# A bidirectional Mamba block with a tree feed-forward on one core: half the startup moved behind the scans, the softplus rounding term split over ScalarE and VectorE, powers by ln and exp on ScalarE, a new timetable

## The chip, the cores and the metric

One core of one Trainium2 chip. The metric is the device time of one execution in microseconds (us). The kernel before takes 1238.64 us (median of 3 runs, 1236.71 to 1246.06).

## The reference

16 sequences of 192 tokens (64 image patches projected by a matrix, then 128 text tokens that are looked up after a longest-suffix match), 192 features, all float32.

```python
h = concat([patches @ proj_w.T + proj_b + pos_emb, emb[rosa(x_txt)] or 0], axis=1)   # 16 x 192 x 192
u = layernorm(h)
# mamba: 384 inner channels, 16 states, forward and backward direction
xz = layer_norm(u) @ in_proj_w.T;  xh, z = halves of xz
for each direction:                       # backward: on the reversed sequence
    xc = silu(causal_conv1d(xh, conv_w, conv_b))              # 4 taps
    x_dbl = xc @ x_proj_w.T               # dt_r (12), B (16), C (16)
    dt = softplus(dt_r @ dt_proj_w.T + dt_proj_b)
    state: h_t = exp(dt_t * A) * h_(t-1) + dt_t * xc_t * B_t
    y_t = sum over states (h_t * C_t) + xc_t * Dskip;  y = y * silu(z)
m = (out_f + out_b) @ out_proj_w.T + u
r = gelu(layer_norm(m) @ fc1_w.T + fc1_b) @ fc2_w.T + fc2_b + m
h = h + r
# fast feed-forward: 21 logits per token, a walk of 10 steps down a tree by the
# sign of the logits, gelu(logit) summed per node reached, times 21 output rows
result = h + fff(layernorm(h))
```

## The kernel before

The 16 sequences are worked in 8 blocks of two sequences; a block has 6 units (3 chunks of 128 channels, 2 directions), a unit 8 phases of two states each, so that a block has 48 phases and the whole kernel 384. In each phase TensorE fills a bank with dt\*x\*B (`fill`), ScalarE makes the decays by two exps (`decays`), VectorE runs the scan over 768 elements, GpSimd multiplies the result by C (`product`), and TensorE sums it over the states by matmuls with the identity (`reduce`), LAG phases later. Everything else (projections, convolution, softplus, layer norms, feed-forward of the block before, the tree walk) is placed into these phases by the timetables PRE and POST, which say in which phase TensorE makes a product in bank 6 or 7 and in which one it is taken out. Each engine runs its list strictly in this order and waits on counting semaphores. The softplus is max(x,0) + ln(1+e), with e = exp(-|x|), and subtracts the rounding lost in 1+e. Ahead of the first phase the text matching, the gather of ids and embedding rows by indirect DMA, the image projection and the whole preparation of block 0 run by themselves; behind the last one the feed-forward of the last block does.

Of the kernel before, what the change touches and what calls it, by code (L numbers as in the profile page):

```python
# [17 lines left out]
PER = 2  # L18
# [19 lines left out]
AHEAD, LAG = 4, 3  # L38
# [3 lines left out]

PRE = {
# [4 lines left out]
}  # L48
POST = {
# [5 lines left out]
}  # L55

EXP_AFTER = 3
LN_AFTER = 3
SOFT_AFTER = (5, 6, 7, 8)
STATS_AT = 31  # L60
POWER_AT = 34
NORMALISE_AT = 39
ROWS_AT = 10
BIAS_AT = 10
RESID_AT = 13
GELU_AT = 23
SILU_AT = 23
WALK_AT = (40, 41, 42)
NORM0_AT = (12, 12, 14)
NORM1_AT = (28, 29, 30)  # L70


NEXT = ("X1a", "X1b", "H0", "H1", "H2", "XP", "BTF", "Z0", "D0", "D1", "U0")
BEFORE = ("Y2", "OUTP0", "OUTP1", "NORM_T0", "NORM_T1", "FC1_0", "FC1_1", "FC1_2", "FC2_0", "FC2_1", "FFF_T0", "FFF_T1",
          "LOGITS", "COEF_T", "FFF_OUT0", "FFF_OUT1")
BY_DVE = ("H0", "H1", "H2", "BTB", "BTF", "Y0", "Y1", "Y2", "OUTP0", "OUTP1", "FC2_0", "FC2_1", "FFF_OUT0", "FFF_OUT1")
# [41 lines left out]

EXPS, LNS, SOFTS = softs((EXP_AFTER,)), softs((LN_AFTER,)), softs(SOFT_AFTER)


def build(nc, A, out):
    ctx = ExitStack()
    with ctx:
# [3 lines left out]
        def sem(name):  # L128
# [18 lines left out]
        mhalf = sb("mhalf", [128, 2, TILES])  # L147
# [15 lines left out]
        one_e = sb("one_e", [128, 2, COLS])  # L163
# [20 lines left out]
        pad = sb("pad", [128, 1])  # L184
        pst = sb("pst", [128, TILES, 6])
# [23 lines left out]
        eq, run = (hflat[:, i * 2048:(i + 1) * 2048] for i in range(2))  # L209
        cflat = crep[:, :, :].rearrange("p a b -> p (a b)")  # L210
# [15 lines left out]
            "txt_loaded", "img_loaded", "w_loaded", "keyT_ready", "rosa_idx", "ids_lo", "ids_hi", "emb_lo", "emb_hi",  # L226
            "text_masked", "img_ready", "img_taken", "consts_set", "key_ready", "exp_a", "a_ready", "diag_ready", "pro",
            "filled", "scanned", "zeros_set", "decay_ready", "prodd", "reduced", "y_taken",
            "pre_full", "pre_free", "post_full", "post_free", "dt_ready",
            "soft_e", "soft_l", "soft_v", "soft_w", "soft_o", "dtu_ready", "mid_ready", "conv_ready", "silu_done", "gate_ready", "c_written", "ln_v", "ln_stats", "ln_p", "ln_rs",  # L230
            "x1_ready", "x1_zero", "hh_u", "res_b", "res_h", "post_v", "post_stats", "post_p", "post_rs", "m_ready", "v_ready",
# [7 lines left out]
        def bank_of(n):  # L239
            return 6 if n in PRE else 7  # L240

# [37 lines left out]

        def cols_of(a, t):  # L280
# [8 lines left out]
        def flat(x):  # L289
            return x.rearrange("p c x -> p (c x)")  # L290

        WLOADS = [(w_in[:, :, :], "w_in"), (w_x[:, :, :], "w_x"), (w_dt[0:XD, :], "w_dt"), (w_dt[64:64 + XD, :], "w_dt"),
                  (w_out[:, :, :], "w_out"),
                  (w_fc1[:, :, :], "w_fc1"), (w_fc2[:, :, :], "w_fc2"), (w_fin[:, :, :], "w_fin"),
                  (w_fout[:, :], "w_fout"), (taps[:, :, :], "taps"), (chan[:, :, :], "chan"),
                  (gains[:, :, :], "gains"), (fc2_bias[:, :], "fc2_bias"), (a_neg[:, :, :, :], "a_log")]
# [4 lines left out]
        def _(sp):  # L301
            xpad = A["x_pad"]
            sp.dma_start(shifted.rearrange("p (b i) -> p b i", b=NSEQ).bitcast(I32),
                         bass.AP(xpad.tensor, 0, [[1, 128], [2 * LTXT, NSEQ], [1, LTXT]])).then_inc(S["txt_loaded"], 16)
            sp.dma_start(plain.rearrange("p (b i) -> p b i", b=NSEQ).bitcast(I32),
                         bass.AP(xpad.tensor, LTXT, [[0, 128], [2 * LTXT, NSEQ], [1, LTXT]])).then_inc(S["txt_loaded"], 16)
            sp.dma_start(jrow, A["c_jrow"]).then_inc(S["txt_loaded"], 16)
            sp.dma_start(ident[:, :], A["c_ident"]).then_inc(S["txt_loaded"], 16)
            sp.dma_start(boff[:, :], A["c_boff"]).then_inc(S["txt_loaded"], 16)
            sp.dma_start(w_tok, A["w_tok"]).then_inc(S["img_loaded"], 16)  # L310
            sp.dma_start(pos, A["pos"]).then_inc(S["img_loaded"], 16)
            sp.dma_start(tok_bias, A["tok_bias"]).then_inc(S["img_loaded"], 16)
            sp.dma_start(patches, A["patches"]).then_inc(S["img_loaded"], 16)
# [46 lines left out]
        def _(pool):  # L360
            g = nc.gpsimd
            g.memset(mhalf[:, :, :], -0.5).then_inc(S["consts_set"], 1)

            pool.wait_ge(S["rosa_idx"], 1)

# [11 lines left out]
            class Steps:  # L377


                def __init__(self, name, base):  # L380
                    self.name, self.n = name, base

                def done(self, ins):
                    self.n += 1
                    ins.then_inc(S[self.name], 1)
                    pool.wait_ge(S[self.name], self.n)

            def ln_power(kk):

                s = Steps("ln_p", 2 * kk)  # L390
                at_least(pool, "ln_stats", kk + 1)
                g.tensor_scalar(ve[:, 0, :], mv1[:, 1, :], EPS, None, ALU.add)
                s.done(g.tensor_scalar(ve[:, 1, :], mv1[:, 1, :], 1.0 + EPS, EPS * EPS, ALU.mult, ALU.add))
                s.done(g.tensor_tensor(rs[:, kk, :, :], ve[:, :, :], mhalf[:, :, :], ALU.pow))
# [3 lines left out]
            def post_power(kk, which):  # L398
                s = Steps("post_p", 4 * kk + 2 * which)
                at_least(pool, "post_stats", 2 * kk + which + 1)  # L400
# [38 lines left out]
            TREE_V = 16  # L439

            def walk(kk, part):
                s = Steps("tree_v", TREE_V * kk + (0, 4, 7)[part])
                reached, coef = tree[:, 0, :, :], tree[:, 1, :, :]

                def level(n0, n1):
                    m = tree[:, 0:1, :, n0:n1].broadcast_to([128, 2, TILES, n1 - n0])
                    for off, go in ((1, go_l), (2, go_r)):
                        ins = g.tensor_tensor(tree[:, :, :, 2 * n0 + off:2 * n1 + off - 1:2], m, go[:, :, :, n0:n1],
                                              ALU.mult)
                    s.done(ins)  # L450

                if part == 0:
                    at_least(pool, *free(kk, "LOGITS"))
                    s.done(g.tensor_scalar(go_r[:, 0, :, :], logit[:, :, :], 0.0, None, ALU.is_gt))
                    g.tensor_tensor(go_r[:, 1, :, :], go_r[:, 0, :, :], act_l[:, :, :], ALU.mult)
                    s.done(g.tensor_scalar(go_l[:, 0, :, :], go_r[:, 0, :, :], -1.0, 1.0, ALU.mult, ALU.add))
                    s.done(g.tensor_tensor(go_l[:, 1, :, :], go_l[:, 0, :, :], act_l[:, :, :], ALU.mult))

                    at_least(pool, *full(kk - 1, "COEF_T"))
                    level(0, 1)  # L460
                elif part == 1:
                    level(1, 3)
                    level(3, 7)
                    level(7, 10)
# [680 lines left out]
```

## Time and profile before

| | before |
|---|---|
| median of 3 runs | 1238.64 us |
| profiled execution, its own time | 1235.38 us |
| its span | 1233.6 us |
| granted TensorE clock, mean | 0.937 of full speed |
| TensorE matmul busy | 1069.9 us (87%) |
| GpSimd busy | 1003.0 us (81%) |
| VectorE busy | 881.1 us (71%) |
| ScalarE busy | 793.0 us (64%) |

The busy times are unions over an engine's instructions, so that matmuls which overlap are counted once. The shares are means over three stages: a startup of about 120 us, the loop over the phases, and about 66 us behind it. In the rows below, PE is TensorE's matmul, DVE VectorE, ACT ScalarE, POOL GpSimd; L with a number is a line of the kernel before.

### The profile page before, as it was taken

What the parts mean: (1) busy time and instruction counts of PE and PEld (TensorE: products, weight loads), DVE (VectorE), ACT (ScalarE), POOL (GpSimd) and SP (SyncE); (2) the same over time, 40 slices, a digit from 0 to 9 for tenths busy, and PEclk for the clock granted to TensorE, in tenths of its full rate; (3) what the DMA queues carried; (4) which work ended last, traced back from release to release, by engine and by line L of the source; (5) the groups of instructions that cost most, each with busy time, mean ns of one, the idle gap of its engine ahead of it and who ended that gap; (6) DMA issues with size and microseconds to landing.
All of it is one profiled execution on the core that took longest, in us unless ns stands there. A gap on an engine that the chain in (4) does not pass through costs nothing.

```text
span 1233.6 us, 24547 instructions
## 1 busy us (share of the span) xinstructions
PE 1069.9 (87%) x9544; PEld 594.7 (48%) x9544; DVE 881.1 (71%) x886; ACT 793.0 (64%) x1523; POOL 1003.0 (81%) x909
## 2 busy tenths in 40 slices
PE   1404899999899989999999999999999999999853
PEld 1301454555555555555555555555555455555432
DVE  6213688887887878787878887787878777778501
ACT  0003777767977687677876787669767776678321
POOL 0560798998899889988999989988998899999802
PEclk9755898999999999999999999999999999999966
DMA  7020211111102030302021110203030202020000
GB/s 220 13 38 2 103 64 41 68 38 37 68 16 100 2 104 3 113 1 91 16 74 40 63 41 28 88 2 103 3 114 1 103 3 88 27 90 14 11 1 10
DMA packets 32189, 63.04 MB, mean 51 GB/s; under 512 B 6429, under 2 KB 14730, under 8 KB 31946
## 3 DMA queue, kind: packets, MB, share of 16 engines
q1 hardware_dynamic: 30794, 59.89, 14.9%
q0 software_dynamic: 1280, 1.58, 0.9%
q8 instruction: 76, 1.25, 0.4%
q14 instruction: 39, 0.32, 0.1%
HBM read 58.71 MB, written 2.75 MB: 50 GB/s over the span
## 4 chain that ended last, share of the span: by engine, by line
PE 51%; POOL 23%; ACT 10%; DVE 7%; issue 6%; DMA 1%; SPq 1%; ACTq 0%; POOLq 0%; DVEq 0%
PE ps L850 16%; PE ps L836 15%; POOL hring L491 13%; PE ps L782 4%; PE ps L741 3%; PE ps L802 3%; ACT decay L657 3%; PE ps L770 3%; DVE hring L1012 2%; PE ps L736 2%; PE ps L751 2%; PE ps L720 1%; DVE xc L1001 1%; POOL tok L367 1%; PE ps L757 1%
## 5 line engine op out<-in xcount | busy, mean ns | idle before, releaser
L1012 DVE TENSOR_TENSOR_SCAN hring<-decay,ps 128x768 f32<-128x768 f32 x384 | 658.8, 1744 | 143.1 <-PE ps L836 141.6
L491 POOL TENSOR_TENSOR hring<-hring,crep 128x768 f32<-128x768 f32 x384 | 692.4, 1820 | 54.8 <-DVE hring L1012 52.8
L657 ACT ACTIVATE decay<-dt,a_neg 128x382 f32<-128x382 f32 x768 | 414.2, 605 | 0.6 <-DVE hring L1012 0.3
L836 PE MATMUL ps<-diagB,dtuT 64*128 64x128 f32 x4608 | 378.2, 292 | 18.1 <-DVE hring L1012 17.3
L836 PEld LDWEIGHTS ps<-diagB,dtuT 64*128 64x128 f32 x4608 | 302.7, 189 | 176.4 <-issue 109.3
L850 PE MATMUL ps<-hring,ident 64*64 64x384 f32 x3072 | 338.8, 511 | 7.8 <-ACT yhalf L670 3.1
L850 PEld LDWEIGHTS ps<-hring,ident 64*64 64x64 f32 x3072 | 82.7, 132 | 63.8 <-POOL hring L491 10.3
L1037 DVE TENSOR_TENSOR hh<-ps,hh 128x384 f32<-128x384 f32 (+1 forms) x48 | 21.8, 454 | 102.9 <-PE ps L782 70.0
L741 PE MATMUL ps<-x1T,w_in 96*128 96x396 f32 x96 | 48.2, 593 | 38.0 <-DVE xc L1001 37.1
L670 ACT ACTIVATE yhalf<-ps 128x384 f32<-128x384 f32 x96 | 41.7, 486 | 59.7 <-PE ps L850 59.2
L413 POOL TENSOR_TENSOR one_e<-one_e,dtu 128x384 f32<-128x384 f32 x48 | 48.2, 1004 | 38.3 <-ACT one_e L645 38.3
L978 DVE TENSOR_TENSOR diagB<-mask,ps 128x1024 f32<-128x1024 f32 x48 | 56.4, 1205 | 10.6 <-PE ps L763 10.6
L770 PE MATMUL ps<-yhalf,mask 128*64 128x384 f32 x192 | 61.5, 513 | 1.1 <-ACT yhalf L670 1.1
L557 ACT ACTIVATE dt<-ps,chan 128x384 f32<-128x384 f32 x48 | 27.7, 577 | 51.4 <-PE ps L751 51.0
L589 ACT ACTIVATE mid<-ps,chan,taps 128x384 f32<-128x384 f32 x24 | 16.0, 666 | 60.2 <-PE ps L741 60.2
L1001 DVE SCALAR_TENSOR_TENSOR xc<-ps,taps,xc 128x384 f32<-128x384 f32 x96 | 53.3, 605 | 0.0
L751 PE MATMUL ps<-xdbl,w_dt 44*128 44x384 f32 x96 | 47.6, 579 | 6.2 <-ACT xdbl L550 5.4
L741 PEld LDWEIGHTS ps<-x1T,w_in 96*128 96x128 f32 x96 | 16.0, 205 | 67.8 <-DVE xc L1001 39.5
L416 POOL TENSOR_TENSOR log_e<-log_e,one_e 128x384 f32<-128x384 f32 x48 | 48.2, 1005 | 0.2
L419 POOL TENSOR_TENSOR dt<-dt,log_e 128x384 f32<-128x384 f32 x48 | 48.1, 1002 | 0.2
L423 POOL TENSOR_TENSOR dtu<-dt,xc 128x384 f32<-128x384 f32 x48 | 48.1, 1002 | 0.1
L802 PE MATMUL ps<-pT,w_fc 96*128 96x384 f32 x96 | 42.0, 552 | 6.9 <-ACT gl L571 6.0
(120 smaller groups left out, 1049.8 us busy)
## 6 DMA issues: line engine op xcount, KB each, us to landing
crep<-c_rows SPq DMA_DIRECT2D x128, 384.0 KB, 3.6
decay<-in_x_pad SPq DMA_DIRECT2D x2, 1024.0 KB, 7.4
crep<-in_patches SPq DMA_DIRECT2D x1, 2048.0 KB, 9.7
out<-hh SPq DMA_DIRECT2D x16, 96.0 KB, 2.5
c_rows<-xdbl SPq DMA_DIRECT2D x64, 6.0 KB
out<-hh SPq DMA_DIRECT2D x16, 48.0 KB, 2.4
w_in<-in_w_in SPq DMA_DIRECT2D x1, 576.0 KB
w_fc<-in_w_fc SPq DMA_DIRECT2D x2, 288.0 KB
```

The source lines that it names most:

```text
L491: g.tensor_tensor(h, h, crep[:, i, :], ALU.mult).then_inc(S["prodd"], 1)
L657: ins = a(dst[:, :, n, 0:L - 1], src, ACT.Exp, scale=a_neg[:, dr, c, 2 * i + n:2 * i + n + 1])
L741: ins = mm(ps[:, bank, 0:PER * WIDE], w_in[:, part, c * 128:(c + 1) * 128], x1T[:, k % 2, part, :], start=(part == 0), stop=(part == 1))
L751: ins = mm(out, w_dt[dt_rows(dr), c * 128:(c + 1) * 128], natural(xdbl[dt_rows(dr), k % 2, :]), start=True, stop=True, tile_position=(64 * ...
L770: ins = mm(ps[part * 64:part * 64 + 64, bank, 0:COLS], mask[:, :], yhalf[:, y, part, :], start=(j == 0), stop=(j == 1), tile_position=(0, ...
L782: ins = mm(ps[rows, 7, col:col + width], x[:, at:at + rows.stop - rows.start], w, start=(i == 0), stop=(i == len(terms) - 1), tile_positio ...
L802: ins = mm(post_bank, w_fc1[:, part, c * 128:(c + 1) * 128], pT[:, part, :], start=(part == 0), stop=(part == 1))
L836: ins = mm(bank[:, :, p, :], dtuT[rows, (UNITS * k + u) % 2, p, :], diagB[rows, dr, p, 2 * i * SPAN:(2 * i + 2) * SPAN], start=True, stop= ...
L850: ins = mm(ps[odd * 64:odd * 64 + 64, 4 + h, 0:COLS], lhs[rows, rows], rhs(odd)[rows], start=start, stop=stop, tile_position=(h * 64, odd ...
L978: ins = v.tensor_tensor(diagB[:, dr, p, :].rearrange("p (n t) -> p n t", t=SPAN), mask[:, :].rearrange("p (a t) -> p a t", a=1).broadcast_ ...
L1001: ins = v.scalar_tensor_tensor(dst, x[:, :, at:at + L], taps[:, c, TAPS - 1 - s:TAPS - s], padded(mid[:, :]) if s == 1 else dst, ALU.mult, ...
L1012: v.tensor_tensor_scan(hring[:, Q % HRING, :][:, way], decay[:, Q % DECAYS, dr:dr + PHASE][:, way], filled[:, way], 0.0, ALU.mult, ALU.add ...
```

## The change

The startup is split: text matching, ids and embedding rows, and images of the first two blocks (4 sequences) go first; the weights that block 0 needs first come next; the other images are projected after the H products of block 0, and the other 12 embedding gathers are issued by GpSimd one in every second phase of block 0 instead of ahead of all phases (their 12 id lookups stay ahead). For block 0 the three H products have banks of their own. In the softplus ScalarE writes 1+e to bank 6 or 7 (uses W0 to W5 of the timetable), VectorE makes the lost rounding (1+e)-1-e from there in one instruction, and GpSimd has three 128x384 operations for each unit instead of four. The powers of -0.5 of the layer norms go from GpSimd to ScalarE as exp(-0.5 ln). The order of matmuls in Y0 to Y2 and in the third tile of each token product alternates between the two 64-column halves of TensorE instead of doing one half after the other. `reduce` runs 4 phases behind instead of 3. In the last block the feed-forward's products use the scan's banks too, a Gelu table is loaded ahead of time, and the tree walk goes to VectorE. All places in the timetables are new.

```diff
@@ -35,45 +35,50 @@
...
-AHEAD, LAG = 4, 3
+AHEAD, LAG = 4, 4
...
-    "FC1_1": ((17, 17), 18), "FC1_2": ((19, 21), 23), "FC2_0": ((26, 26), 27), "FC2_1": ((27,), 28),
...
+    "FC1_1": ((18, 18), 20), "FC1_2": ((20, 22), 24), "FC2_0": ((24, 25), 27), "FC2_1": ((29,), 30),
...
-EXP_AFTER = 3
-LN_AFTER = 3
-SOFT_AFTER = (5, 6, 7, 8)
-STATS_AT = 31
...
 WALK_AT = (40, 41, 42)
...
+        def bank_at(k, n):
+            return LAST.get(n, bank_of(n)) if k == BLOCKS - 1 else bank_of(n)
+
+        def conv_bank(k, c):
+
+            return 6 if k else (6, 2, 1)[c]
...
+
+            text(0, FIRST, "txt_lo")
+            for dst, name in ((jrow, "c_jrow"), (ident[:, :], "c_ident"), (boff[:, :], "c_boff")):
+                sp.dma_start(dst, A[name]).then_inc(S["txt_lo"], 16)
+            for dst, name in ((w_tok, "w_tok"), (pos, "pos"), (tok_bias, "tok_bias")):
+                sp.dma_start(dst, A[name]).then_inc(S["img_lo"], 16)
+            images(0, 2, "img_lo")
+            text(FIRST, NSEQ, "txt_hi")
+
+            sp.wait_ge(S["ids_lo"], 16 * FIRST)
+            for dst, name in WFIRST:
+                sp.dma_start(dst, A[name]).then_inc(S["w_first"], 16)
+            images(2, BLOCKS, "img_hi")
             for dst, name in WLOADS:
...
+                at_least(pool, "post_p", 2 * kk + which + 1)
 
                 at_least(pool, ("v_ready", "m_ready")[which], kk + which)
-                s.done(g.tensor_scalar(pve[:, :], pmv[:, 1, :], EPS, None, ALU.add))
-                s.done(g.tensor_tensor(prs[:, :], pve[:, :], mhalf[:, 0, :], ALU.pow))
                 g.tensor_tensor(pnb[:, :], prs[:, :], pnegm[:, :], ALU.mult).then_inc(S["post_rs"], 1)
 
             def soft(k, j, step):
 
                 U, dr, c = UNITS * k + j, j // CH, j % CH
-                e, w, ln, x = dtu[:, U % 2, :], one_e[:, U % 2, :], log_e[:, U % 2, :], dt[:, U % 3, :]
+                e, ln, x = dtu[:, U % 2, :], log_e[:, U % 2, :], dt[:, U % 3, :]
                 if step == 0:
                     at_least(pool, "soft_l", U + 1)
-                    g.tensor_tensor(w, w, e, ALU.subtract).then_inc(S["soft_v"], 1)
+                    at_least(pool, *free(k, f"W{j}"))
+                    g.tensor_tensor(ln, ln, lost[:, U % 2, :], ALU.subtract).then_inc(S["soft_w"], 1)
                 elif step == 1:
-                    pool.wait_ge(S["soft_v"], U + 1)
-                    g.tensor_tensor(ln, ln, w, ALU.subtract).then_inc(S["soft_w"], 1)
-                elif step == 2:
                     pool.wait_ge(S["soft_w"], U + 1)
                     g.tensor_tensor(x, x, ln, ALU.add).then_inc(S["dt_ready"], 1)
...
             for b in range(FIRST, NSEQ):
                 ids(b)
-            pool.wait_ge(S["ids_hi"], 16 * (NSEQ - FIRST))
-            for b in range(FIRST, NSEQ):
-                rows(b)
             for k in range(-1, BLOCKS + 1):
                 for q in range(PHASES):
                     if 0 < k * PHASES + q <= BLOCKS * PHASES:
                     for j, step, ahead in SOFTS.get(q, ()):
                         if 0 <= k + ahead < BLOCKS:
                             soft(k + ahead, j, step)
-                    if q == POWER_AT and 0 < k + 2 < BLOCKS:
-                        ln_power(k + 2)
+                    if k == 0 and q in ROWS_HI:
+                        if q == ROWS_HI[0]:
+                            pool.wait_ge(S["ids_hi"], 16 * (NSEQ - FIRST))
+                        rows(FIRST + ROWS_HI.index(q))
+                    if q == POWER_AT and 1 < k + 2 < BLOCKS:
+                        ln_offsets(k + 2)
...
+            def ln_factors(kk):
+
+                at_least(act, "ln_stats", kk + 1)
+                a(ve[:, 0, :], mv1[:, 1, :], ACT.Ln, bias=eps[:, 0:1])
+                a(ve[:, 1, :], mv1[:, 1, :], ACT.Ln, scale=1.0 + EPS, bias=eps[:, 1:2]).then_inc(S["ln_e"], 1)
+                act.wait_ge(S["ln_e"], kk + 1)
+                a(rs[:, kk, :, :], ve[:, :, :], ACT.Exp, scale=-0.5).then_inc(S["ln_p"], 1)
+
+            def post_factors(kk, which):
+                n = 2 * kk + which
+                at_least(act, "post_stats", n + 1)
+                a(pve[:, :], pmv[:, 1, :], ACT.Ln, bias=eps[:, 0:1]).then_inc(S["post_e"], 1)
+                act.wait_ge(S["post_e"], n + 1)
+                a(prs[:, :], pve[:, :], ACT.Exp, scale=-0.5).then_inc(S["post_p"], 1)
 
...
                 at_least(act, "dt_ready", U - 1)
-                w, e = one_e[:, U % 2, :], dtu[:, U % 2, :]
-                a(w, e, ACT.Identity, bias=1.0).then_inc(S["soft_o"], 1)
-                a(log_e[:, U % 2, :], e, ACT.Ln, bias=1.0)
-                act.wait_ge(S["soft_o"], U + 1)
-                a(w, w, ACT.Identity, bias=-1.0).then_inc(S["soft_l"], 1)
+                e = dtu[:, U % 2, :]
+                n = f"W{j}"
+                at_least(act, "pre_free" if n in PRE else "post_free", before(k, n))
+                a(ps[:, bank_of(n), 0:COLS], e, ACT.Identity, bias=1.0).then_inc(S[full(k, n)[0]], 1)
+                a(log_e[:, U % 2, :], e, ACT.Ln, bias=1.0).then_inc(S["soft_l"], 1)
 
...
+                bank = bank_at(k, n)
                 out = ps[:, bank, 0:COLS]
-                if part == 0:
+                if n[0] == "H":
+                    bank = conv_bank(k, int(n[1]))
+                    if bank < 6 and part == 0:
...
+                        for h in range(2):
+                            ins = mm(ps[h * 64:h * 64 + 64, bank, 0:COLS], mask[:, :], yhalf[:, y, h, :],
+                                     start=(j == 0), stop=(j == 1), tile_position=(0, h * 64))
                 else:
                     ins = behind(k, n, part)
                 if part == len((PRE if n in PRE else POST)[n][0]) - 1:
                     ins.then_inc(S["pre_full" if n in PRE else "post_full"], 1)
 
-            def by_token(col, width, t, terms, stride=L):
-                for b in range(1 if t < PER else PER):
-                    rows, at = (slice(0, 128), t * stride + LIMG) if t < PER else \
-                        (slice(b * LIMG, (b + 1) * LIMG), b * stride)
-                    for i, (x, w) in enumerate(terms):
-                        ins = mm(ps[rows, 7, col:col + width], x[:, at:at + rows.stop - rows.start], w,
...
+            def by_token(bank, col, width, t, terms, stride=L):
+                for i, (x, w) in enumerate(terms):
+                    for b in range(1 if t < PER else PER):
+                        rows, at = (slice(0, 128), t * stride + LIMG) if t < PER else \
+                            (slice(b * LIMG, (b + 1) * LIMG), b * stride)
+                        ins = mm(ps[rows, bank, col:col + width], x[:, at:at + rows.stop - rows.start], w,
                                  start=(i == 0), stop=(i == len(terms) - 1), tile_position=(0, rows.start))
                 return ins
...
+            pe.wait_ge(S["img_lo"], 4 * 16)
+            images(0, 2)
+            keys(FIRST, NSEQ, "key_hi")
+            pe.wait_ge(S["w_first"], 16 * len(WFIRST))
             for k in range(-1, BLOCKS + 1):
...
+            def soft_lost(k, j):
+
+                U = UNITS * k + j
+                n = f"W{j}"
+                at_least(dve, *full(k, n))
+
+                at_least(dve, "soft_w", U - 1)
+                v.scalar_tensor_tensor(lost[:, U % 2, :], ps[:, bank_of(n), 0:COLS], -1.0, dtu[:, U % 2, :], ALU.add,
+                                       ALU.subtract).then_inc(is_free(n), 1)
...
+                                    dve.wait_ge(S["img_taken"], BLOCKS)
                         elif n in ("BTB", "BTF"):
...
+                    if k == 0 and q == MASK_HI:
+                        dve.wait_ge(S["emb_hi"], 16 * (NSEQ - FIRST))
...
                         stats(k + 2)
+                    if k == BLOCKS and q in WALK_AT:
+                        walk(dve, k - 1, WALK_AT.index(q))
...
```

(Left out: the rest of the timetables, the tree walk, whose operations are the same, the setting up of buffers and semaphores, and the same split in VectorE's and TensorE's part of the startup.)

## Rows read from the trace of the kernel before

**Rows 1.** The chain of waits, 0 to 120 us (start, length, what)

```profile
15.54 4.43 DVE hring L918
25.64 3.90 DVE decay L925
...
53.80 1.10 POOL tok L367
...
84.89 3.56 DMA h<-in_emb,tok
...
108.90 1.28 ACT L624
```

**Rows 2.** Busy time by stretch (length, PE, PEld, DVE, ACT, POOL, clock, DMA)

```profile
410.00:555.00 145.00, 140.06 (x1321) 77.85 (x1313) 117.24 (x121) 108.44 (x212) 129.95 (x118) 1.00 0.15 47
```

**Rows 3.** PE in order of time at the end of the loop; a GpSimd group

```profile
1169.55 2.76 PE L770 MATMUL ps<-yhalf,mask 128*64 128x384 f32 x8 [1.08 <-ACT yhalf L670]
...
1177.59 1.57 PE L782 MATMUL ps<-w_out,yz 128*64 128x192 f32 x12 [0.65 <-DVE hh L1037]
L413 POOL TENSOR_TENSOR one_e<-one_e,dtu 128x384 f32<-128x384 f32 x48 | 48.2, 1004 | 38.3 <-ACT one_e L645 38.3
```

More of the change, by code:

```diff
@@ L37 @@
 DECAYS, HRING = 6, 6
-AHEAD, LAG = 4, 3
+AHEAD, LAG = 4, 4
 WIDE = L + 2 * MARGIN
 PRE = {
[4 rows of a table removed]
[5 rows of a table added]
 }
 POST = {
[5 rows of a table removed]
-}
-EXP_AFTER = 3
-LN_AFTER = 3
-SOFT_AFTER = (5, 6, 7, 8)
-STATS_AT = 31
[5 rows of a table added]
+}
+EXP_AFTER = 2
+SOFT_AFTER = (5, 6, 6)
+STATS_AT = 33
 POWER_AT = 34
[L62 to L67, printed above, removed]
+NORMALISE_AT = 42
+ROWS_AT = 9
+RESID_AT = 22
+GELU_AT = 24
+SILU_AT = 25
 WALK_AT = (40, 41, 42)
-NORM0_AT = (12, 12, 14)
-NORM1_AT = (28, 29, 30)
-NEXT = ("X1a", "X1b", "H0", "H1", "H2", "XP", "BTF", "Z0", "D0", "D1", "U0")
+NORM0_AT = (13, 14, 15)
+NORM1_AT = (30, 30, 32)
+BIAS_AT = 8
+NEXT = ("X1a", "X1b", "H0", "H1", "H2", "XP", "BTF", "Z0", "D0", "D1", "U0", "W0", "W1")
 BEFORE = ("Y2", "OUTP0", "OUTP1", "NORM_T0", "NORM_T1", "FC1_0", "FC1_1", "FC1_2", "FC2_0", "FC2_1", "FFF_T0", "FFF_T1",
           "LOGITS", "COEF_T", "FFF_OUT0", "FFF_OUT1")
-BY_DVE = ("H0", "H1", "H2", "BTB", "BTF", "Y0", "Y1", "Y2", "OUTP0", "OUTP1", "FC2_0", "FC2_1", "FFF_OUT0", "FFF_OUT1")
+BY_DVE = ("W0", "W1", "W2", "W3", "W4", "W5", "H0", "H1", "H2", "BTB", "BTF", "Y0", "Y1", "Y2", "OUTP0", "OUTP1", "FC2_0", "FC2_1", "FFF_OUT0", "FFF_OUT1")
+ROWS_HI, MASK_HI = tuple(range(1, 25, 2)), 28
 def off(name):
@@ L278, in by_part, with walk, step, level @@
             return x.rearrange("p (b j t) -> p b j t", b=PER, t=SPAN)
+        TREE_V = 16
+        def walk(eng, kk, part):
+            done = TREE_V * kk + (0, 4, 7)[part]
+            reached, coef = tree[:, 0, :, :], tree[:, 1, :, :]
+            def step(ins):
+                nonlocal done
+                done += 1
+                ins.then_inc(S["tree_v"], 1)
+                eng.wait_ge(S["tree_v"], done)
+            def level(n0, n1):
+                m = tree[:, 0:1, :, n0:n1].broadcast_to([128, 2, TILES, n1 - n0])
+                for off, go in ((1, go_l), (2, go_r)):
+                    ins = eng.tensor_tensor(tree[:, :, :, 2 * n0 + off:2 * n1 + off - 1:2], m, go[:, :, :, n0:n1],
+                                          ALU.mult)
+                step(ins)
+            if part == 0:
+                at_least(eng, *free(kk, "LOGITS"))
+                step(eng.tensor_scalar(go_r[:, 0, :, :], logit[:, :, :], 0.0, None, ALU.is_gt))
+                eng.tensor_tensor(go_r[:, 1, :, :], go_r[:, 0, :, :], act_l[:, :, :], ALU.mult)
+                step(eng.tensor_scalar(go_l[:, 0, :, :], go_r[:, 0, :, :], -1.0, 1.0, ALU.mult, ALU.add))
+                step(eng.tensor_tensor(go_l[:, 1, :, :], go_l[:, 0, :, :], act_l[:, :, :], ALU.mult))
+                at_least(eng, *full(kk - 1, "COEF_T"))
+                level(0, 1)
+            elif part == 1:
+                level(1, 3)
+                level(3, 7)
+                level(7, 10)
+            else:
+                add = lambda x, y: eng.tensor_tensor(x, x, y, ALU.add)
+                part = go_l[:, 0, :, 10:12]
+                eng.tensor_tensor(part, reached[:, :, 10:12], reached[:, :, 12:14], ALU.add)
+                step(add(reached[:, :, 20:21], reached[:, :, 14:15]))
+                step(add(part[:, :, 0:1], part[:, :, 1:2]))
+                step(add(reached[:, :, 20:21], part[:, :, 0:1]))
+                x = go_r[:, 0, :, :]
+                step(eng.tensor_tensor(x[:, :, 10:21], reached[:, :, 10:21], act_l[:, :, 10:21], ALU.mult))
+                step(add(x[:, :, 10:15], x[:, :, 15:20]))
+                add(x[:, :, 14:15], x[:, :, 20:21])
+                step(add(x[:, :, 10:12], x[:, :, 12:14]))
+                eng.tensor_scalar(x[:, :, 20:21], act_l[:, :, 20:21], 5.0, None, ALU.mult)
+                step(add(x[:, :, 10:11], x[:, :, 11:12]))
+                step(add(x[:, :, 10:11], x[:, :, 14:15]))
+                step(add(coef[:, :, 20:21], x[:, :, 10:11]))
+                add(coef[:, :, 20:21], x[:, :, 20:21]).then_inc(S["coef_ready"], 1)
@@ L302, in _, with text, images @@
             xpad = A["x_pad"]
[L303 to L313, printed above, removed]
+            def text(b0, b1, done):
+                for dst, at, step in ((shifted, 0, 1), (plain, LTXT, 0)):
+                    sp.dma_start(dst.rearrange("p (b i) -> p b i", b=NSEQ)[:, b0:b1, :].bitcast(I32),
+                                 bass.AP(xpad.tensor, 2 * LTXT * b0 + at, [[step, 128], [2 * LTXT, b1 - b0], [1, LTXT]]))\
+                        .then_inc(S[done], 16)
+            def images(k0, k1, done):
+                sp.dma_start(patches[:, :, k0 * 128:k1 * 128], A["patches"][:, :, k0 * 128:k1 * 128]).then_inc(S[done], 16)
+            text(0, FIRST, "txt_lo")
[9 more added lines that the diff above has]
+            images(2, BLOCKS, "img_hi")
             for dst, name in WLOADS:
@@ L522, in _ @@
                             add_rows(k - 1)
-                        if q in WALK_AT:
-                            walk(k - 1, WALK_AT.index(q))
+                        if q in WALK_AT and k < BLOCKS:
+                            walk(pool, k - 1, WALK_AT.index(q))
         @block.scalar
@@ L565, in take @@
                     half = int(n[-1])
-                    a(pT[:, half, :], post_bank[0:HALF, :], ACT.Identity, scale=gains[:, 2, half:half + 1],
+                    a(pT[:, half, :], src[0:HALF, :], ACT.Identity, scale=gains[:, 2, half:half + 1],
                       bias=gains[:, 3, half:half + 1]).then_inc(done, 1)
+                    if half and k == BLOCKS - 1:
+                        nc.scalar.preload_act_table_set("gelu_and_others")
                 elif n[:3] == "FC1":
@@ L697, in _ @@
                             soft_exp(k + ahead, j)
-                    for j, _, ahead in LNS.get(q, ()):
-                        if 0 <= k + ahead < BLOCKS:
-                            soft_log(k + ahead, j)
+                    for n, _ in PRE_PE.get(q, []) + POST_PE.get(q, []):
+                        if n[0] == "W" and there(k, n):
+                            soft_log(k + off(n), int(n[1]))
                     if k > 0:
@@ L706, in _ @@
                         for which, at in enumerate((NORM0_AT, NORM1_AT)):
+                            if q == at[1]:
+                                post_factors(k - 1, which)
                             if q == at[2]:
@@ L710, in _ @@
                         silu(k)
-                    if q == NORMALISE_AT and 0 < k + 2 < BLOCKS:
+                    if k == -1 and q == PRE["H1"][1][0]:
+                        normalise(1)
+                    if q == POWER_AT and 1 < k + 2 < BLOCKS:
+                        ln_factors(k + 2)
+                    if q == NORMALISE_AT and 1 < k + 2 < BLOCKS:
                         normalise(k + 2)
@@ L862, in reduce, with keys, images @@
                     .then_inc(S["reduced"], 1)
[L864 to L880 removed]
+            def keys(b0, b1, ready):
+                pe.wait_ge(S[ready], 1)
+                for b in range(b0, b1):
+                    ins = nc.tensor.transpose(ps[:, b // 4, b % 4 * 128:(b % 4 + 1) * 128],
+                                              run[:, b * 128:(b + 1) * 128], ident[:, :])
+                ins.then_inc(S["keyT_ready"], 1)
+            def images(k0, k1):
+                for k in range(k0, k1):
+                    if k >= 2:
+                        pe.wait_ge(S["img_taken"], k - 1)
+                    for f in range(FK):
+                        ins = mm(ps[:, 4 + k % 2, 0:DIM], patches[:, f, k * 128:(k + 1) * 128], w_tok[:, f, :],
+                                 start=(f == 0), stop=(f == FK - 1))
+                    ins.then_inc(S["img_ready"], 1)
+            pe.wait_ge(S["txt_lo"], 5 * 16)
+            keys(0, FIRST, "key_lo")
+            pe.wait_ge(S["img_lo"], 4 * 16)
+            images(0, 2)
+            keys(FIRST, NSEQ, "key_hi")
+            pe.wait_ge(S["w_first"], 16 * len(WFIRST))
             for k in range(-1, BLOCKS + 1):
@@ L883, in _ @@
                     Q = k * PHASES + q
+                    if k == -1 and q == PRE["XP"][0][0]:
+                        pe.wait_ge(S["img_hi"], 16)
+                        images(2, BLOCKS)
+                        pe.wait_ge(S["w_loaded"], 16 * len(WLOADS))
                     if Q == -1:
                         pe.wait_ge(S["img_taken"], BLOCKS)
-                        pe.wait_ge(S["rosa_idx"], 1)
+                    if Q == -1:
+                        pe.wait_ge(S["diag_ready"], 1)
                     if 0 <= Q + 1 < BLOCKS * PHASES:
@@ L891, in _ @@
                     for n, part in PRE_PE.get(q, []) + POST_PE.get(q, []):
-                        if there(k, n):
+                        if n[0] != "W" and there(k, n):
                             project(k + off(n), n, part)
@@ new lines, in images @@
+            def images(k0, k1):
+                for k in range(k0, k1):
+                    dve.wait_ge(S["img_ready"], k + 1)
+                    v.tensor_tensor(tile(k, 2), ps[:, 4 + k % 2, 0:DIM], pos, ALU.add).then_inc(S["img_taken"], 1)
+            once.done(v.memset(ones, 1.0))
+            keys(0, FIRST, "txt_lo", 5 * 16, "key_lo")
+            v.tensor_tensor(mask[:, :], ident[:, 0:SPAN], ident[:, SPAN:128], ALU.add)
+            longest(0, FIRST, 1, "rosa_lo")
+            dve.wait_ge(S["img_lo"], 4 * 16)
@@ L928, in _ @@
+            once.done(v.tensor_tensor(pos, pos, tok_bias, ALU.add))
+            images(0, 2)
+            keys(FIRST, NSEQ, "txt_hi", 2 * 16, "key_hi")
+            dve.wait_ge(S["key_hi"], 1)
+            v.memset(decay[:, :, 0:PHASE + 1:L], 0.0).then_inc(S["zeros_set"], 1)
+            dve.wait_ge(S["w_first"], 16 * len(WFIRST))
             v.tensor_scalar(a_neg[:, :, :, :], a_neg[:, :, :, :], 80.0, None, ALU.min).then_inc(S["exp_a"], 1)
@@ L1073, in _ @@
                                 conv(kk, int(n[1]), op)
+                            if k == -1 and i == 1 and n != "H0":
+                                images(2 if n == "H1" else 4, 4 if n == "H1" else BLOCKS)
+                                if n == "H2":
+                                    dve.wait_ge(S["img_taken"], BLOCKS)
                         elif n in ("BTB", "BTF"):
```

222 lines of the change are left out of this document (81 added, 141 removed), and 17 rows, old and new, of tables (POST, PRE).

## The prediction

> Three stages change, and I price each by itself.
>
> Startup. Before, the chain runs through VectorE passes over all 16 sequences, then through GpSimd's id and row gathers for the last twelve, from 53.80 us to the landing at 88.45 us; block 0's convolutions and its Silu table load at 108.90 us stand behind that [rows 1]. The change takes those 35 us off the chain, though the other images' matmuls now sit between block 0's convolutions (about 5 us back), and it shortens the 4.43 and 3.90 us passes by working on a quarter first (some 10 us with their neighbours). The twelve row gathers, about 1 us each, return on GpSimd in block 0, which has little slack. Sum: 40 us saved.
>
> Loop. PE is busy 140.06 of 145 us at clock 1.00, GpSimd 129.95 and VectorE 117.24 [rows 2]; a block takes about 131 us. So PE bounds it, and GpSimd's 6 us a block less for the softplus and some 3 for the powers [rows 3] give little alone; they end waits. What counts is that the Y product's eight matmuls, 2.76 us one after another on one column half, now alternate halves and may overlap, 1.2 us less for each of 24; the third tile's 1.57 us shrinks too [rows 3]. That is 4 to 5 us a block. VectorE gains six operations of some 0.6 us, which it can hold. With one more phase of lag, I take 35 us for the loop, of which the new timetable may lose half.
>
> End. The last block's products in banks of their own, the Gelu table loaded early, quicker powers and a walk on VectorE: 8 us.
>
> The sum is 1239 - 83 = 1156 us. The strongest way to be slower: the new uses of banks 6 and 7 chain ScalarE, VectorE and PE, and stall PE by 2 us in each of the 48 units, 96 us more, for a time of about 1250 us with the overlap gained nowhere. I see little of that, as PE has only 3% idle time to begin with and the places are spread.
>
> I predict 1157 us, with a range of 1122 to 1190; faster by over 1% 0.95, within 1% 0.03, slower 0.02.

## The result and the profile after

| | before | after |
|---|---|---|
| median | 1237.68 us (4 runs, 1236.71 to 1246.06) | 1166.51 us (4 runs, 1163.35 to 1167.25) |
| ratio after to before | | 0.9406, 95% interval 0.9361 to 0.9451 |
| span of the profiled execution | 1233.6 us | 1161.6 us |
| granted TensorE clock, mean | 0.937 | 0.950 |

The change is faster by 71 us. The page's first part, for the kernel after (busy time, share of the span, instructions):

```profile
span 1161.6 us, 24616 instructions
PE 1045.8 (90%) x9544; PEld 580.5 (50%) x9544; DVE 912.9 (79%) x970; ACT 799.5 (69%) x1542; POOL 924.9 (80%) x779
```

The first and the last of the 384 scans cut both spans into the same three stages. The summary of the scan's line, before and after (the first and last start stand behind the durations):

```profile
L1012 DVE TENSOR_TENSOR_SCAN hring<-decay,ps x384: 1719/1752/1755, 129.7 to 1160.5; 128x768 f32<-128x768 f32 x192
```

```profile
L1100 DVE TENSOR_TENSOR_SCAN hring<-decay,ps x384: 1721/1745/1756, 79.6 to 1105.0; 128x768 f32<-128x768 f32 x192
```

| stage | before | after | difference |
|---|---|---|---|
| startup, to the first scan | 129.7 us | 79.6 us | -50.1 |
| loop, first to last scan | 1030.8 us | 1025.4 us | -5.4 |
| end, from the last scan | 73.1 us | 56.6 us | -16.5 |

So seven tenths of the gain is startup, and the loop, which is 88% of the span, gives almost nothing. The chain of waits in the startup, after (start, length, what); it answers to [rows 1]:

```profile
7.89 1.23 DVE hring L990
9.15 0.70 DVE decay L992
...
28.18 7.81 DMA h<-in_emb,tok
...
49.54 2.73 DVE xc L1079 x5
...
60.13 1.28 ACT L659
```

The text scan over a quarter of the sequences takes 1.23 us instead of 4.43, the twelve late gathers are no longer on the chain, and the Silu table load comes at 60.13 us instead of 108.90. The row of 0.70 us is the text pass behind it, 2.29 us before. The other long row of [rows 1], 3.90 us at 25.64, has no counterpart in this chain. It was not a pass over the text but the filling of the whole `decay` buffer with zeros (first row below, before). The changed kernel zeroes only the 30 places a partition that need it (second row, after):

```profile
L925 DVE MEMSET decay<- x1: 3903/3903/3903, 25.6 to 25.6; 128x4614 f32 x1
```

```profile
24.65 0.08 DVE L1021 MEMSET decay<- 128x30 f32 x1
```

Now the blocks, in busy time by stretch with the columns of [rows 2]. First, after: the third block of the eight, and block 0.

```profile
338.50:468.70 130.20, 126.34 (x1189) 68.96 (x1190) 109.82 (x113) 98.70 (x192) 112.00 (x97) 0.99 0.16 52
79.60:206.90 127.30, 111.99 (x1044) 61.07 (x1046) 111.31 (x102) 86.72 (x170) 113.83 (x79) 0.91 0.22 65
```

The same two blocks before:

```profile
382.50:515.00 132.50, 127.56 (x1187) 70.41 (x1187) 106.62 (x106) 98.66 (x190) 121.47 (x110) 1.00 0.16 52
129.70:249.00 119.30, 111.71 (x1050) 60.07 (x1051) 100.50 (x82) 89.90 (x178) 110.57 (x77) 0.95 0.18 64
```

From scan to scan, the six middle blocks took 133.5, 132.5, 132.5, 133.0, 133.0 and 132.6 us before and 131.6, 130.2, 130.1, 130.2, 130.1 and 131.3 after: 13.6 us less. Block 0 took 8.0 us more, the last block 0.1 more. Within rounding, that makes the 5.4 us. GpSimd's busy time in a middle block fell from about 121.5 to 112.0 us, VectorE's rose from 106.6 to 109.8, and TensorE's fell by no more than 1.2, from 127.6 to 126.3, though its own group for Y shrank. The Y products as a group, before and after (busy us in all, mean ns of one):

```profile
L770 PE MATMUL ps<-yhalf,mask 128*64 128x384 f32 x192 | 61.5, 513 | 1.1 <-ACT yhalf L670 1.1
```

```profile
L821 PE MATMUL ps<-yhalf,mask 128*64 128x384 f32 x192 | 36.3, 499 | 1.1 <-ACT yhalf L705 1.1
```

The same 192 matmuls, each of about the same mean duration (513 and 499 ns), cover 36.3 instead of 61.5 us: more of them run at the same time. TensorE in order of time at the end, after, answers to [rows 3] (in brackets, TensorE's idle time before the row and what ended it):

```profile
1113.56 1.51 PE L821 MATMUL ps<-yhalf,mask 128*64 128x384 f32 x8 [1.08 <-ACT yhalf L705]
1115.82 3.31 PE L833 MATMUL ps<-w_out,yz 128*128 128x192 f32 x24 [0.74 <-DVE yz L1109]
1123.44 1.49 PE L765 MATMUL ps<-ident,yz 128*96 128x128 f32 x6 [4.31 <-ACT yz L650]
1125.78 6.23 PE L857 MATMUL ps<-pT,w_fc 96*128 96x384 f32 x12 [0.85 <-ACT pT L583]
1133.97 3.31 PE L833 MATMUL ps<-w_fc,gl 128*128 128x192 f32 x24 [1.96 <-ACT gl L710]
```

### The profile page after: what moved, and what is told of

Same layout as the page of the kernel before. It is cut to its first block, busy times and chain, and to the rows that moved or that the text cites. A ratio compares the mean times of both kernels' runs of the same rounds, so it can differ in the third digit from the quotient of the medians.

```text
span 1161.6 us, 24616 instructions
## 1 busy us (share of the span) xinstructions
PE 1045.8 (90%) x9544; PEld 580.5 (50%) x9544; DVE 912.9 (79%) x970; ACT 799.5 (69%) x1542; POOL 924.9 (80%) x779
## 4 chain that ended last, share of the span: by engine, by line
PE 56%; POOL 14%; ACT 10%; issue 9%; DVE 8%; DMA 1%; SPq 0%; ACTq 0%; DVEq 0%; POOLq 0%
PE ps L905 18%; PE ps L891 18%; POOL hring L505 10%; DVE hring L1100 4%; PE ps L821 3%; PE ps L786 3%; PE ps L833 2%; PE ps L801 2%; PE ps L857 2%; PE ps L791 2%; ACT decay L692 2%; PE ps L765 2%; PE ps L796 2%; DVE diagB L1056 2%; DVE xc L1079 1%
## 5 line engine op out<-in xcount | busy, mean ns | idle before, releaser
L891 PEld LDWEIGHTS ps<-diagB,dtuT 64*128 64x128 f32 x4608 | 298.9, 191 | 179.7 <-issue 91.8
L891 PE MATMUL ps<-diagB,dtuT 64*128 64x128 f32 x4608 | 373.3, 294 | 17.0 <-DVE hring L1100 15.7
L476 POOL TENSOR_TENSOR log_e<-log_e,lost 128x384 f32<-128x384 f32 x48 | 48.1, 1001 | 33.0 <-DVE lost L1090 33.0
L786 PE MATMUL ps<-x1T,w_in 96*128 96x384 f32 x96 | 43.4, 536 | 0.0
L490 POOL TENSOR_TENSOR h<-h,fc_bias 128x576 f32<-128x576 f32 x8 | 11.3, 1412 | 37.9 <-ACT hh L643 37.9
L857 PE MATMUL ps<-pT,w_fc 96*128 96x384 f32 x96 | 39.5, 528 | 0.8 <-ACT pT L583 0.8
L1079 DVE SCALAR_TENSOR_TENSOR xc<-ps,taps,mid 128x384 f32<-128x384 f32 x48 | 27.2, 608 | 15.2 <-ACT mid L609 13.2
```

Source lines behind the costliest of these rows:

```text
L476: g.tensor_tensor(ln, ln, lost[:, U % 2, :], ALU.subtract).then_inc(S["soft_w"], 1)
L786: ins = mm(out, w_in[:, part, e * 128:(e + 1) * 128], padded(x1T[:, k % 2, part, :])[:, :, MARGIN:MARGIN + L], start=(part == 0), stop=(pa ...
L857: ins = mm(out, w_fc1[:, part, c * 128:(c + 1) * 128], pT[:, part, :], start=(part == 0), stop=(part == 1))
L891: ins = mm(bank[:, :, p, :], dtuT[rows, (UNITS * k + u) % 2, p, :], diagB[rows, dr, p, 2 * i * SPAN:(2 * i + 2) * SPAN], start=True, stop= ...
L1079: ins = v.scalar_tensor_tensor(dst, x[:, :, at:at + L], taps[:, c, TAPS - 1 - s:TAPS - s], padded(mid[:, :]) if s == 1 else dst, ALU.mult, ...
```

## Why block 0 became slower

VectorE, GpSimd and TensorE in order of time, after, in the second half of block 0:

```profile
153.47 8.86 DVE L1030 TENSOR_SCALAR h<-h,flag 128x192 f32<-128x192 f32 x12
162.36 1.75 DVE L1100 TENSOR_TENSOR_SCAN hring<-decay,ps 128x768 f32<-128x768 f32 x1
```

```profile
149.03 10.66 POOL L505 TENSOR_TENSOR hring<-hring,crep 128x768 f32<-128x768 f32 x6
```

```profile
164.17 1.65 PE L891 MATMUL ps<-diagB,dtuT 64*128 64x128 f32 x12 [5.23 <-DVE hring L1100]
```

```profile
L1030 DVE TENSOR_SCALAR h<-h,flag x16: 308/310/6339, 36.0 to 162.0; 128x192 f32<-128x192 f32 x16
```

The twelve masks of the late text rows should take at most 12 times 0.31 us. The first of them is recorded with 6.34 us, from 153.47 to 159.81 us, and GpSimd's uninterrupted row of six products ends at 159.69 us. The next scan starts at 162.36 us, and TensorE has waited 5.23 us for it before its next product. In two more runs with the same order of work there, which are told below (one bank for the last block, and the filled gap), the first mask is recorded with 6.33 and 7.89 us, and each ends with a row of GpSimd products. Their twelve masks:

```profile
153.88 8.85 DVE L1030 TENSOR_SCALAR h<-h,flag 128x192 f32<-128x192 f32 x12
```

```profile
149.37 10.41 DVE L1036 TENSOR_SCALAR h<-h,flag 128x192 f32<-128x192 f32 x12
```

The Trainium skill, in "SBUF — State Buffer", section "Who interferes with whom", says that `tensor_scalar` can run in a mode that uses the pair of ports which VectorE shares with GpSimd, and that whoever issues first then has the pair for its whole instruction and the other is blocked. The short `tensor_scalar` instructions of the later blocks agree with this. Nineteen of them in the changed kernel's trace are recorded with 0.4 to 1.2 us instead of 0.17, and each ends within 0.05 us of the end of the one GpSimd instruction that was running when it began. Two rows, VectorE and GpSimd:

```profile
244.84 1.20 DVE L1138 TENSOR_SCALAR pnegm<-pmv 128x3 f32<-128x3 f32 x1
```

```profile
242.41 5.37 POOL L505 TENSOR_TENSOR hring<-hring,crep 128x768 f32<-128x768 f32 x3
```

Here GpSimd's row goes on to 247.78 us, and VectorE is through at 246.04. So a row of GpSimd products does not as a rule keep VectorE out for longer than one of them. There is one more exception, in the kernel that has the new order of matmuls alone: a 128x3 `tensor_scalar` with 3.57 us beside three GpSimd instructions in a row. Why the mask waited until the fourth product had ended stays open. One run, told below, put the gathers and the mask ahead of the phases; no run moved the mask alone.

## The experiments

**Only the order of matmuls (Y0 to Y2 and the third tile), on the kernel before.** In Y0 to Y2 both halves now come in the later one of the two phases that they had.

```diff
-    "Y0": ((37, 39), 40), ... "Y1": ((44, 46), 47),   "Y2": ((5, 5), 6)
+    "Y0": ((39,), 40), ... "Y1": ((46,), 47),   "Y2": ((5,), 6)
-    ins = mm(ps[part * 64:part * 64 + 64, bank, 0:COLS], mask[:, :], yhalf[:, y, part, :],
-             start=(j == 0), stop=(j == 1), tile_position=(0, part * 64))
+    for h in range(2):
+        ins = mm(ps[h * 64:h * 64 + 64, bank, 0:COLS], mask[:, :], yhalf[:, y, h, :],
+                 start=(j == 0), stop=(j == 1), tile_position=(0, h * 64))
```

(and `by_token` with its two loops exchanged, as in the change)

> The kernel before with only the order of matmuls in Y0 to Y2 and in the third tile of the token products changed (alternating column halves). Theory of the prediction: TensorE bounds the loop, so the 25 us that the Y group lost between the two traces (61.5 to 36.3 us busy) come off nearly whole: loop 1031 us from first to last scan falls to about 1003, total about 1209. Rival: other waits end last in most phases, TensorE's saved time turns into idle time: total 1228 to 1236, TensorE's idle time in a middle block grows from 4.9 us by about 2.

Measured: 1236.08 us, ratio to before 0.998 (0.9938 to 1.0022). Busy time by stretch, the third block:

```profile
383.40:516.10 132.70, 128.33 (x1187) 70.85 (x1185) 106.53 (x107) 98.65 (x190) 121.46 (x111) 0.96 0.17 52
```

The order alone is worth nothing that can be told from zero. Its loop, from the first to the last scan, is even 4.6 us longer than before (1035.4 against 1030.8), and its end 3.5 us shorter (69.6 against 73.1). And the time is not idle time, as the rival had it: TensorE is busy for 128.33 us, not less than before (127.56). What changed is the granted clock, 0.96 in this block and 1.00 in the same block before. In this block it stands at half speed, 1.2 GHz, for 3.4 us from 451.2 and for 6.8 us from 488.7 us, the first right behind a gap of 1.76 us:

```profile
451.00 1.54 PE L837 MATMUL ps<-diagB,dtuT 64*128 64x128 f32 x12 [1.76 <-DVE hring L1013]
```

The gap alone does not decide it: the kernel before has it in all six middle blocks too, and only the last three of these show a fall behind it, of 3.4 us each. Over the six middle blocks the clock is at half speed for 10 us before and for 58 us with the new order.

**The same, and one 128x384 operation less for GpSimd in each unit.** This kernel leaves the rounding that is lost in 1+e out of its result; ScalarE and VectorE do the same work as before.

```diff
                 if step == 0:
-                    at_least(pool, "soft_l", U + 1)
-                    g.tensor_tensor(w, w, e, ALU.subtract).then_inc(S["soft_v"], 1)
+                    return
                 elif step == 1:
-                    pool.wait_ge(S["soft_v"], U + 1)
+                    at_least(pool, "soft_l", U + 1)
...
-                a(w, w, ACT.Identity, bias=-1.0).then_inc(S["soft_l"], 1)
+                a(w, w, ACT.Identity, scale=0.0).then_inc(S["soft_l"], 1)
```

> The same, and GpSimd leaves out its first softplus operation (the third ScalarE pass writes 0 instead, so the rounding term is left out of the result; all other work stays). Where TensorE bounds the loop, 48 us less of GpSimd work change under 5 us against the order alone. Rival: GpSimd's products (17.6% of the chain of waits in the middle blocks of before) bound it together with TensorE: 15 us or more below the order alone, and then the order pays only together with it.

Measured: 1222.32 us, ratio 0.9875 (0.9797 to 0.9953), so 14 us under the order alone, about what the rival named; the two intervals just overlap. Two neighbouring blocks of this run, by stretch:

```profile
512.90:643.10 130.20, 123.99 (x1189) 68.82 (x1187) 105.92 (x107) 98.61 (x190) 113.91 (x103) 1.00 0.15 49
643.10:775.80 132.70, 128.37 (x1189) 70.83 (x1187) 106.00 (x106) 98.61 (x190) 117.67 (x105) 0.96 0.17 55
```

The same instructions of TensorE, once with the clock at 1.00 and once at 0.96: TensorE is busy for 123.99 or for 128.37 us, and the block takes 130.20 or 132.70. The order's real saving on TensorE is thus 3.6 us a block (127.56 to 123.99), and a fall of the clock takes 4.4 us of TensorE time and 2.5 us of the block back. Two of the six middle blocks of this run are without a fall, in the run with the order alone none. A middle block with the falls takes 132.7 us or more here, no less than with the order alone; most of the rest of the 14 us is in the first and the last block. The run does not say what the lighter GpSimd gives without the new order: no run did that alone.

**The 12 late gathers and their mask back ahead of the phases, on the kernel after.**

```diff
             for b in range(FIRST, NSEQ):
                 ids(b)
+            pool.wait_ge(S["ids_hi"], 16 * (NSEQ - FIRST))
+            for b in range(FIRST, NSEQ):
+                rows(b)
...
+            dve.wait_ge(S["emb_hi"], 16 * (NSEQ - FIRST))
+            mask_text(FIRST, NSEQ)
+            dve.wait_ge(S["text_masked"], 2)
             for k in range(-1, BLOCKS + 1):
```

> The changed kernel with the 12 late embedding gathers and their mask put back ahead of all phases. If the gathers are the main cause of the startup's 50 us: first scan from 79.6 to about 110 us (+30), block 0 from 127.3 back to about 119 us (-8), total +22, about 1189 us. Rival: the startup became short by the split of text, images and weights and by the banks of the H products: first scan moves by under 10 us, total about 1170.

Measured: 1187.98 us in one run, a span of 1186.2 us.

```profile
L1099 DVE TENSOR_TENSOR_SCAN hring<-decay,ps x384: 1718/1744/1756, 108.4 to 1126.7; 128x768 f32<-128x768 f32 x192
```

The first scan starts 28.8 us later than in the changed kernel, about as expected, and block 0 is 5.9 us shorter (121.4 us, expected 119). So the late gathers are the main cause of the startup's gain, and net of block 0 and the rest they are worth 21.5 us of the total. No mask is recorded with more than 0.32 us here. The loop takes 1018.3 us, 12.5 less than before: so much do the other changes give in it.

The other 21.3 us of the startup's 50.1 (129.7 to 108.4) can be split in this trace, at the landing of the last embedding row:

```profile
71.49 3.52 DMA h<-in_emb,tok
```

It lands at 75.0 us, before it was 88.45. So 13.4 us are won ahead of it, by the text that is worked in parts and the smaller filling with zeros, and 7.9 us behind it, by what the change does to the images, the weights and the banks of the H products, which no run separated.

**The last block's feed-forward in one bank, on the kernel after.**

```diff
-        LAST = {"OUTP1": 0, "NORM_T1": 1, "FC1_1": 2, "FC1_2": 3, "FC2_1": 0, "FFF_T1": 1, "FFF_OUT1": 2}
+        LAST = {}
```

> The changed kernel with the last block's feed-forward in bank 7 alone. If the banks of their own are the main part of the 16.5 us that the end lost: from last scan to end 56.6 goes to about 64 us (FC1's three products 6.2 to about 10 us, the rest by the gaps between pairs), total about 1174. Rival: the end is shorter by the overlap of matmuls, the walk on VectorE and the powers: under 3 us more.

Measured: 1174.03 us in one run; span 1172.2 us, from the last scan (1105.5 us) to the end 66.7 us, 10.1 more than in the changed kernel. TensorE in order of time:

```profile
1128.04 2.90 PE L857 MATMUL ps<-pT,w_fc 96*128 96x384 f32 x4 [0.85 <-ACT pT L583]
1131.60 2.93 PE L857 MATMUL ps<-pT,w_fc 96*128 96x384 f32 x4 [0.67 <-ACT gl L590]
1135.20 2.93 PE L857 MATMUL ps<-pT,w_fc 96*128 96x384 f32 x4 [0.67 <-ACT gl L590]
```

These three pieces, with a wait for ScalarE between them, span 10.1 us; with banks of their own they are one piece of 6.23 us. Of the other 6.4 us of the end's 16.5, the order of matmuls alone gave 3.5 on the kernel before. That leaves some 3 us for the powers, the Gelu table and the walk on VectorE together.

**Filling TensorE's gaps, on the kernel with the order alone.**

```diff
+            def filler(n):
+                for _ in range(n):
+                    mm(ps[:, 4, 400:512], ident[:, :], ident[:, 0:112], start=False, stop=False)
...
+                    if 0 < k < BLOCKS and q == 24:
+                        filler(5)
...
+                            if n == "LOGITS" and k < BLOCKS:
+                                filler(2)
```

> The kernel with the order of matmuls alone, plus useless matmuls in TensorE's idle gaps: five 128x112 products at the top of phase 24 (a gap of 1.76 us in the trace) and two ahead of the logits (0.72 us), in blocks 1 to 7, into free columns of the accumulator bank. Theory of the clock: in the order-alone kernel the granted clock is at half speed for 10.2 us in most blocks after these gaps, and blocks with that take 132.7 us where blocks without it take 130.2 in the run with less GpSimd work; with the gaps filled the clock stays at 1.00, a block takes about 130.3 us, total about 1221 (more work, less time). Rival: the clock costs nothing on the path, a block stays at 132.7 us, total 1236 or more.

Measured: 1231.95 us, ratio 0.9917 (0.9887 to 0.9947), with the kernel before at 1241.06 us beside it. That is less than the theory's 15 us under the order alone, whose ratio of 0.998 has an interval that overlaps this one. The falls of the clock in phases 24 to 41 are gone, but most blocks keep their length. The third block by stretch, and TensorE in order of time near its end:

```profile
380.00:513.00 133.00, 127.43 (x1201) 71.33 (x1202) 106.49 (x106) 98.77 (x190) 122.58 (x111) 0.99 0.16 53
```

```profile
500.15 0.88 PE L855 MATMUL ps<-hring,ident 64*64 64x384 f32 x8
502.82 0.49 PE L817 MATMUL ps<-ident,tree 128*21 128x128 f32 x3 [1.79 <-POOL tree L466]
```

At the scan of phase 45 the block is 1.3 us ahead of the same place before (120.07 against 121.41 us from its start). Then TensorE waits 1.79 us for GpSimd's tree walk, and the lead is gone. Five of the six middle blocks have this wait, and in three of them the clock falls right behind it. The two that have the wait and no fall still take 132.8 and 131.7 us; the one without the wait takes 130.45. So the clock theory is half right: with the clock kept up, GpSimd ends last next, and the block does not become much shorter.

**Filling the gap in the changed kernel.**

```diff
+                            if n == "D5" and 0 < k < BLOCKS:
+                                filler(5)
```

> The changed kernel with five such useless matmuls ahead of D5 (a gap of 1.75 us in the trace, after which the clock is at half speed for 3.4 us in each middle block), in blocks 1 to 7. Theory of the clock: the middle blocks go from 130.1 to about 129 us, total about 1160 against 1166.5. Rival: the changed kernel's blocks are bound at 130.1 us by something else, and the filler changes nothing or costs its own time, total 1166 to 1172.

Measured: 1167.46 us, ratio 0.9407 (0.9342 to 0.9471), the same as without. The fifth block by stretch, and TensorE behind the filled gap (the last row is the same place in the changed kernel):

```profile
598.00:728.10 130.10, 125.99 (x1197) 69.22 (x1193) 109.73 (x112) 98.72 (x192) 111.85 (x97) 1.00 0.15 53
```

```profile
678.86 0.88 PE L909 MATMUL ps<-hring,ident 64*64 64x384 f32 x8 [1.90 <-ACT yhalf L705]
```

```profile
679.58 0.88 PE L905 MATMUL ps<-hring,ident 64*64 64x384 f32 x8 [0.34 <-ACT yhalf L705]
```

The clock is at 1.00 in this block, and it takes 130.10 us, as in the changed kernel (130.20): behind the place of the slow stretch TensorE now waits 1.90 us for ScalarE to empty the accumulators, instead of 0.34. The rival holds. In four of the changed kernel's six middle blocks the half-speed stretch of 3.4 us is absorbed by that wait and costs nothing. In the first and the last of the six it is 6.8 us long, and they take 131.6 and 131.3 us, against 130.4 and 130.2 with the gap filled. One block of the filled run still has a fall, later in the block, and takes 131.7 us, so that the total stays the same.

## Why the prediction was right in the sum and wrong in its terms

The main cause of the measured outcome, 1237.68 to 1166.51 us, is the startup: the first scan starts at 79.6 instead of 129.7 us, mainly because twelve of the sixteen gathers of embedding rows no longer stand ahead of it. With these twelve gathers and their mask put back ahead of the phases, and all else as changed, the first scan starts at 108.4 us and the kernel takes 1187.98 us: 28.8 us of the startup are those gathers, and 21.5 us of the total, as they cost time in block 0. The end, from the last scan, gives another 16.5 us, the loop of 384 phases 5.4.

- **Startup, forecast 40 us less, measured 50.1.** The chain of waits was read rightly for its main part: id and row gathers for the last twelve sequences from 53.80 us to a landing at 88.45 us. The 35 us for them, less 5 us for the images between the convolutions, are 28.8 us measured. What was set too low is the rest: 10 us forecast, 21.3 measured. Two passes of 4.43 and 3.90 us were to shrink by working on a quarter of the text first. The first did, to 1.23 us. The second was misread: it filled the whole `decay` buffer with zeros, and in the changed kernel 0.08 us of that are left. With the gathers put back, their last row lands 13.4 us earlier than before, and another 7.9 us are won behind that landing, where the weights and images come in the order of their need and the H products no longer wait for one another's bank.
- **The price of the late gathers in block 0.** The forecast named twelve microseconds of GpSimd work there and gave them no place in the sum. Block 0 grew from 119.3 to 127.3 us; with the gathers and the mask in front it takes 121.4. The largest single stall in it is not a gather, but one VectorE mask of the gathered rows that is recorded with 6.34 instead of 0.31 us and ends with a row of six GpSimd products. Two more runs, with the last block's products in one bank and with a gap of TensorE filled, show the same (6.33 and 7.89 us), and TensorE waits 5.23 us for the scan behind it. No run moved the mask alone, so its share of the 5.9 us is read from the trace.
- **Loop, forecast 35 us less, measured 5.4. This is the step that failed.** Even with the late gathers in front, so that block 0 does not carry them, the loop lost only 12.5 us (1030.8 to 1018.3). The step ran: TensorE is busy 97% of the loop, the Y products will overlap, so TensorE's saved time comes off. The overlap is real: 61.5 us of Y products became 36.3. But that order alone, put on the kernel before, gave 1236.08 us, a ratio of 0.998 (0.9938 to 1.0022). Two things stood against it. First the clock: with the new order it was at half speed for 58 us of the six middle blocks instead of 10, and in the third block TensorE was busy for 128.33 us with less to do than in the 127.56 us before. Two neighbouring blocks of one run, with the same instructions of TensorE, show the price: 123.99 us busy and 130.20 us long at a granted clock of 1.00, 128.37 busy and 132.70 long at 0.96. Then GpSimd: with the gaps filled by useless matmuls the clock held through most of a block, and TensorE then waited 1.79 us for GpSimd's tree walk at the end of five of the six. "97% busy" did not mean that the other engines had room. A smaller misreading went with it: a middle block was taken as 131 us and was 132.5 to 133.5.
- **GpSimd's lighter softplus was perhaps given too little.** The forecast said that it gives little alone and ends waits. With one GpSimd operation less in each unit, the kernel with the new order took 1222.32 us, 14 us less than without. Two of its six middle blocks kept the clock up and took 130.2 us; the others took 132.7 or more, no less than without. In the changed kernel, which has the order, the lighter GpSimd and a new timetable, all six stand at 130.1 to 131.6. With its gap of 1.75 us filled and the clock at 1.00 a block is still 130.10 us long, and TensorE waits for ScalarE instead. What the lighter GpSimd gives with the old order of matmuls was not run, so that it is not shown that it takes both.
- **End, forecast 8 us, measured 16.5.** The banks of their own alone are 10.1 us: without them the end takes 66.7 instead of 56.6 us. The three products of the feed-forward's first layer are 3.9 us of that; the others in the last block also lose their waits for the one before to be taken out. The new order of matmuls alone made the end 3.5 us shorter.
- **The way to be slower** that was named, new uses of banks 6 and 7 that stall TensorE by 2 us in each unit, did not show: TensorE's idle time in a middle block went from 4.9 to 3.9 us. VectorE's new operation takes 0.54 us (forecast 0.6) and waits 14.4 us in total over the kernel.

The sum was 83 us less, with 10 and 8.5 us too little in the startup and the end and 30 us too much in the loop. That these partly cancelled was luck; the 71 us lie well inside the range for that reason, and not because the account of the loop held.

What stays open: how the 7.9 us of the startup behind the landing are shared, how much the new timetable itself adds in the loop, why the clock falls behind the same gap in some blocks and not in others, and why the mask waited for four GpSimd products.

## What to carry to other kernels

Cut the span at the same instruction in both traces (here the first and the last scan) before pricing a change: a startup of 10% of the time gave 70% of the gain, as little in it overlaps. Here 28.8 us off its chain were 21.5 us off the total. In a loop where one engine is busy 97% and another 92%, work taken from the first alone may buy nothing, as here; ask what ends last once it is gone, and what the clock does. When work moves from the startup into a full loop, look also at what must wait for it there: the longest stall that the late gathers left in block 0 was one mask of their rows, and not one of their twelve issues. And look up what a long row of the chain is before pricing it: the 3.90 us here were a filling with zeros.

## What the runs showed of the hardware

- Less work can go with a lower granted clock of TensorE. With the new order of the Y products alone, the six middle blocks had 58 us at half speed instead of 10. The third block had none before and two stretches then, of 3.4 and 6.8 us, the first right behind a gap of 1.76 us that had been there before as well without a fall. The 3.6 us of saved TensorE time were gone (128.33 us busy against 127.56). The Trainium skill, in "TensorE: Matmul & The Clock Gate", section "Part 1: The HAM clock gate (the "warmup" mystery)", calls the gate a release by activity: the default state is the throttled one. The stretches at half speed behind gaps agree with that.
- Useless matmuls in TensorE's gaps, seven in each block, did not make a kernel slower (ratios to before 0.9917 with them, 0.998 without; the intervals overlap).
- Matmuls on different halves of TensorE's columns overlap more when they are issued in turn: eight of 384 columns took 1.51 instead of 2.76 us. The Trainium skill, "TensorEngine Tiling (Array Packing)", section "Key Properties", says that different tiles can load weights and multiply in parallel, and the two rows agree.
- A float32 `tensor_scalar` of VectorE, 0.17 us by itself at 128x3, mostly ended with the one GpSimd instruction that ran when it began (0.4 to 1.2 us). At 128x192, 0.31 us by itself, it was recorded with 6.34, 6.33 and 7.89 us in three runs beside an unbroken row of GpSimd products, and ended with the row.
